# Dense neighbour sums in a graph network: all spans by the high half of the features, then all by the low half

### Which function is being tuned?

```python
# layer 0 (ARMA), twice, each in two steps; K = 3 stacks, 128 -> 256 -> 128 features
h = einsum(...)                                   # features times weights
msg = h[:, src, :] * norm[None, :, None]          # norm = dinv[src] * dinv[dst]
agg = segment_sum(swapaxes(msg, 0, 1), dst, n)    # sum over the edges into each node
...
# layer 1 (GCN, with self loops)
msgs = (x @ W)[src] * norm[:, None]
out = segment_sum(msgs, dst, n) + b
# layer 2: typed edges, not by the dense sums
...
# layer 3
neigh = segment_sum(x[src], dst, n)
out = neigh @ W_neigh.T + b_neigh + x @ W_self.T + b_self
```

### What was edited?

In each tile the loop over the two parts goes outside the loop over the seven spans. Before, the order is span 0 high, span 0 low, span 1 high, and so on; after, it is spans 0 to 6 high, then spans 0 to 6 low. The waits for VectorE's cast (`raised_too`) and for a drained bank (`evacuated`), and the neighbour sum's own term, stand in the high round; the signals that a span is summed and that the buffers are used stand in the low round. The one extra chance to make feature tiles in mid-tile moves from behind the fourth span to the end of the high round.

```diff
--- before.py
+++ after.py
@@ -1637,26 +1637,28 @@
 
                 if loops and t == NT - 1:
                     add_loops()
-                for g in range(SPANS):
-                    here = slice(wide(g).start, min(wide(g).start + WIDE, EVEN))
-                    if g == FIRST_SPANS:
-                        pe.wait_ge(raised_too, n + 1)
-                    if b and t == 0:
-                        pe.wait_ge(evacuated, (b - 1) * SPANS + g + 1)
-                    if own is not None and t == NT - 1:
-                        nc.tensor.matmul(ps[:, g, 0:wide(g).stop - wide(g).start], own[1], own[0][:, wide(g)],
-                                         start=False, stop=False)
-                    for part in range(HALVES):
+                for part in range(HALVES):
+                    for g in range(SPANS):
+                        here = slice(wide(g).start, min(wide(g).start + WIDE, EVEN))
+                        if part == 0 and g == FIRST_SPANS:
+                            pe.wait_ge(raised_too, n + 1)
+                        if part == 0 and b and t == 0:
+                            pe.wait_ge(evacuated, (b - 1) * SPANS + g + 1)
+                        if part == 0 and own is not None and t == NT - 1:
+                            nc.tensor.matmul(ps[:, g, 0:wide(g).stop - wide(g).start], own[1], own[0][:, wide(g)],
+                                             start=False, stop=False)
                         last = nc.tensor.matmul(ps[:, g, 0:here.stop - here.start], half(part),
                                                 counts[:, n % 2, here].bitcast(F32R), start=t == 0 and part == 0,
                                                 stop=t == NT - 1 and part == HALVES - 1)
-                    if t == NT - 1:
-                        last.then_inc(summed, 1)
-                    elif g == FIRST_SPANS - 1:
-                        last.then_inc(used_first, 1)
-                        tables_up_to(min(n + AHEAD, 2 * n + 3))
-                    elif g == SPANS - 1 and not loops:
-                        last.then_inc(used, 1)
+                        if part < HALVES - 1:
+                            if g == SPANS - 1 and t < NT - 1:
+                                tables_up_to(min(n + AHEAD, 2 * n + 3))
+                        elif t == NT - 1:
+                            last.then_inc(summed, 1)
+                        elif g == FIRST_SPANS - 1:
+                            last.then_inc(used_first, 1)
+                        elif g == SPANS - 1 and not loops:
+                            last.then_inc(used, 1)
                 if loops and t < NT - 1:
                     add_loops().then_inc(used, 1)
                 tables_up_to(min(n + 1 + AHEAD, 2 * n + 4))
```

### What did one profiled run look like?

How to read it: one execution, slowest core, us unless ns; L and a number is a source line. 1 busy time by engine, 2 the same in 40 slices (tenths; PEclk the granted TensorE clock), 3 DMA queues, 4 the chain that set the end, 5 groups by cost and what they waited for, 6 DMA issues and landing times. The chain is left out here.

```text
span 4260.4 us, 54185 instructions
## 1 busy us (share of the span) xinstructions
PE 3151.3 (74%) x15552; PEld 2507.9 (59%) x15554; DVE 2177.2 (51%) x3834; ACT 1410.3 (33%) x2732; POOL 1996.6 (47%) x2227
## 2 busy tenths in 40 slices
PE   6878665899999799998966878767683544444459
PEld 3545322779999596996735767655552533333348
DVE  8979996425544651556655555434363422222224
ACT  5949575556666663665200000000000000000015
POOL 4727221111111010110276777777756777777751
PEclk8989898999999899999985565555586855555559
DMA  4000156558888392984562222222263222222226
GB/s 168 5 1 1 51 200 200 204 191 293 290 290 286 136 309 92 315 286 175 197 235 67 54 54 53 53 53 54 53 242 122 53 53 53 53 53 53 53 67 209
DMA packets 170983, 572.68 MB, mean 134 GB/s; under 512 B 54368, under 2 KB 63937, under 8 KB 170380
## 3 DMA queue, kind: packets, MB, share of 16 engines
q1 hardware_dynamic: 90838, 396.53, 27.1%
q0 software_dynamic: 79536, 172.73, 14.0%
q10 hardware_dynamic: 390, 0.60, 0.0%
HBM read 405.92 MB, written 163.77 MB: 134 GB/s over the span
## 5 line engine op out<-in xcount | busy, mean ns | idle before, releaser
L2070 PE MATMUL ps_sum_rgcn<-gathered_rgcn,select_sum_rgcn 128*128 x3328 | 971.1, 439 | 570.3 <-SPq L1961 513.5
L2070 PEld LDWEIGHTS ps_sum_rgcn<-gathered_rgcn,select_sum_rgcn 128*128 128x128 f32 x3328 | 760.3, 307 | 637.0 <-issue 635.5
L1650 PE MATMUL ps_sum_arma<-pair_counts_f_sum_arma,parts_sum_arma 128*128 128x448 f32 (+1 forms) x3850 | 852.3, 373 | 14.3 <-ACT pair_counts_f_sum_arma L1691 13.6
L1986 POOL DMA_INDIRECT gathered_rgcn<-by_dst,row x782 | 739.1, 945 | 238.3 <-issue 214.9
L1650 PEld LDWEIGHTS ps_sum_arma<-pair_counts_f_sum_arma,parts_sum_arma 128*128 128x128 f32 x3850 | 708.3, 190 | 68.4 <-issue 15.1
L1986 POOL DMA_INDIRECT gathered_rgcn<-by_src,row x558 | 527.3, 945 | 199.4 <-issue 156.0
L2107 ACT COPY acc_rgcn<-ps_sum_rgcn 128x128 f32<-128x128 f32 x100 | 26.6, 266 | 1640.3 <-PE ps_sum_rgcn L2070 1640.3
L1529 POOL DMA_DIRECT2D rows<-parts_sum_arma x275 | 152.5, 555 | 884.9 <-DVE parts_sum_arma L1738 840.6
L2144 DVE TENSOR_TENSOR select_sum_rgcn<-one_hot_sum_rgcn,ps_coef_sum_rgcn 128x2048 f32<-128x2048 bf16 x52 | 118.9, 2287 | 575.6 <-PE ps_sum_rgcn L2070 575.5
L531 POOL DMA_INDIRECT scattered_rows<-record_sorts,to_row_sorts x254 | 244.0, 960 | 191.0 <-POOLq L199 114.2
L1995 PE MATMUL ps_turn_sum_rgcn<-ident,one_hot_sum_rgcn 128*128 128x128 bf16 x832 | 244.3, 301 | 79.3 <-DVE one_hot_sum_rgcn L2116 51.6
(11 more groups left out here) (466 smaller groups left out, 5132.5 us busy)
## 6 DMA issues: line engine op xcount, KB each, us to landing
blocks_arma_mid<-pairs SPq DMA_DIRECT2D x125, 800.0 KB, 6.3
axT_arma<-pairs SPq DMA_DIRECT2D x100, 800.0 KB, 6.2
pair_counts_arma_sum<-pairs SPq DMA_DIRECT2D x50, 800.0 KB, 6.2
rows<-parts_sum_arma POOLq DMA_DIRECT2D x275, 128.0 KB, 5.5
by_src<-rows_rgcn_tables SPq DMA_DIRECT2D x50, 576.0 KB, 3.8
by_dst<-rows_rgcn_tables SPq DMA_DIRECT2D x50, 576.0 KB, 3.6
exact<-whole_pairs SPq DMA_DIRECT2D x25, 800.0 KB, 3.3
pairs<-whole_pairs POOLq DMA_DIRECT2D x25, 800.0 KB, 5.2
```

Source lines behind the costliest of these rows:

```text
L1650: last = nc.tensor.matmul(ps[:, g, 0:here.stop - here.start], half(part), counts[:, n % 2, here].bitcast(F32R), start=t == 0 and part == 0 ...
L1986: nc.gpsimd.indirect_dma_start(got[:, n % PLACES, :], None, table, bass.IndirectOffsetOnAxis(ap=o.row[:, n % C:n % C + 1], axis=0)).then_i ...
L2070: nc.tensor.matmul(ps[:, bass.ds(slot, P)], select[:, parity, u, :], rows[:, bass.ds(place, D)], start=False, stop=False, skip_group_check ...
```

### What were the times without the change?

| | us |
|---|---|
| median of 3 runs | 4263.36 |
| lowest, highest | 4261.74, 4271.8 |
| profiled execution: time | 4261.65 |
| profiled execution: span | 4260.4 |
| PE busy (15552 matmuls) | 3151.3 |
| PEld busy (15554 weight loads) | 2507.9 |
| DVE busy | 2177.2 |
| ACT busy | 1410.3 |
| the matmuls of the changed line in the arma sums, x3850 | 852.3 busy, 373 ns mean |

### What was expected?

The prediction took TensorE's stream of matmuls as the bound where the change acts. Stalls at pass boundaries (11 us) and later drains at the sums' ends (6.6 us) added 17.6 us to 4263.4, giving 4281 us, range 4264 to 4292.

### What happened to the run time?

Run time went up by 0.66%.

| | before | after |
|---|---|---|
| median, us | 4263.23 (4 runs) | 4293.05 (4 runs) |
| lowest, highest | 4261.74, 4271.8 | 4286.2, 4300.72 |
| profiled execution: time, span | 4261.65, 4260.4 | 4286.2, 4284.9 |
| ratio | | 1.0066, 95% interval 1.0045 to 1.0088 |

The kernel became slower by 0.66%, 28 us by the ratio (19 to 38 us). The median is a microsecond above the range that was predicted, and the ratio times the median before, 4263.36 x 1.0066 = 4291.5 us, is at its upper end; the direction is as predicted, the size (17.6 us) was too small.

What follows compares the result with a forecast made beforehand.

Steps and rivals of the forecast that it cites:

- TensorE bounds the dense sums, and its matmuls keep their number and spacing: In the dense sums TensorE's matmul stream is the bound; no matmul or weight load removed, 4900 matmuls stay 0.21 us apart.
- The rival: In the 4900 dense matmuls, half the excess over 0.187 us comes back, 56 us, time about 4225; over 0.3% faster: 0.14.
- The stall at a pass boundary: Where a pass follows another in the arma sums, TensorE waits 1.4 us for the last span, 8 times: 11 us.
- The ends of the sums: At the ends of the six sums the drain starts up to 1.3 us later, uncovered: 6 to 7 us.
- The casts have slack enough: In the tiles, waits for casts stand 3 to 4 matmuls less favourably, but have over 2 us of slack.

### Why was the prediction right in direction and too small in size?

**The main cause.** A pass sums one set of features over 25 tiles of nodes into seven PSUM banks, one for each span of columns; VectorE then drains the banks, which takes about 3.8 us. The change is slower because this drain begins later while the next pass wants its banks sooner. Where one pass of a sum follows another, TensorE waits for the drain: the first tile of a later pass takes 4.65 instead of 3.27 to 3.32 us in the first arma sum, and 4.9 instead of 3.05 to 3.09 us in the two others, 12.2 us over the eight places. Where a sum ends, the next stage starts later: the four gaps between the first five sums are 8.0 us longer. These two are 20.2 of the 24.5 us between the profiled spans. Changing only the first and the last tile of each pass, 28 of 350 tiles, made the kernel slower by 0.57% (0.40 to 0.74%), and changing only the other 322 tiles by 0.19% (0.07 to 0.31%); the whole change costs 0.66% (0.45 to 0.88%).

**TensorE bounds the dense sums, and its matmuls keep their number and spacing.** Right, to within some ns. Matmuls and weight loads are 3850 each in the arma sums before and after. In the first arma sum a tile takes 3.30 us from start to start on average in either kernel once the first tiles of a pass are over, and 14 matmuls take 3.10 us against 3.07 to 3.12. The small rest was put at nothing: in four passes of the two other arma sums the steady tiles take 280.6 us together instead of 279.1.

**The rival, that changing weights or adding twice in a row into one bank costs something that the new order gives back (56 us of matmuls, for a time of about 4225 us with the drain's cost).** Wrong here. The median distance between the starts of two dense matmuls in the trace is 203 ns before, inside a pair that shares a bank and between two pairs alike, and 206 ns after; nothing came back. The Trainium skill, "TensorE: Matmul & The Clock Gate", section "Step-by-step: what each phase is for", says that the weight load of the next tile runs while the matmul of this one runs. By that rule a repeated load is already hidden and fewer changes of weights gain nothing; the trace agrees, with loads of 188 ns median under matmuls that start every 203 ns, and an unchanged number of loads.

**The stall at a pass boundary, 1.4 us at each of eight.** The mechanism was right and the size nearly: it is 1.36 us at the five boundaries of the first arma sum and 1.8 us at the three others, 12.2 us instead of 11. The term was taken from one boundary of the first sum, whose tiles last 3.30 us; the others' tiles last 3.05 us, so the next pass comes sooner, and the drain there begins 2.2 us after the last tile, not 2.0. The parts were separated. With the new order in the first tile of each pass alone, the banks are asked for sooner, and the eight first tiles take 7.9 us more; with it in the last tile alone, the sums are complete later, and they take 1.3 us more; with both, 11.1 us. They don't add up, because each alone first uses up the slack: in the first arma sum, before, the last bank was drained 5.3 us after the last tile of the pass began and wanted at about 5.8 us.

**The ends of the sums, 6 to 7 us.** Too small. The four gaps grew by 8.0 us in the change, and by 11.5 us with only the last tile changed. The drain's own delay is 1.2 us at each, as forecast; what was missed is TensorE's clock. In the change the gaps grew by 0.3, 1.4, 1.3 and 5.0 us: the first hardly, as TensorE's pause in it is 9.7 to 9.8 us either way, the second and third by little more than the drain's delay, and the fourth, ahead of the gcn sum, by much more. There TensorE is busy 56.7 instead of 52.9 us for the same 221 matmuls, as the granted clock is 0.86 and not 0.90, that is some 20 instead of 14 us at the lower level, 1.2 GHz; with the first and last tile changed, 217 matmuls take 57.7 us at 0.84. With only the last tile changed, TensorE pauses 2.98 instead of 1.77 us behind the first arma sum, and its granted clock in 3.5 us just behind the resumption is 0.57. Behind the same pause in the change, 2.96 us, the clock stays at 1.00. The Trainium skill, same page, section "Why this matters for your kernels", says to keep idle gaps between bursts of matmuls short, as TensorE falls back to the lower level after them. The traces agree in part: behind nine pauses of 1.72 to 1.77 us the clock never fell, behind nine of 2.95 to 2.98 us it fell at once five times, but behind none of the three in the change itself. That the longer pause causes the slow stretch, and that the change causes the longer slow stretch in its fourth gap, was not tested by itself, as no kernel changed the pause without the drain.

**The casts have slack enough.** True for the matmuls of the arma sums, which waited no longer for them (13.8 us, 3 times, against 13.6 us, 3 times). But the later cast is still felt through ScalarE: it casts before it makes the next feature tile ready, VectorE splits that tile before it drains, and so the drain begins 2.0 instead of 1.45 us after the last tile starts even where that last tile has the old order. The prediction had this delay in the change's drain, but not as a cost by itself: with only the middle tiles changed it adds 2.6 us at the boundaries. It also means that two delays coincide there. With only the last tile changed the first bank is complete later, and the drain begins after 1.9 us; with only the middle tiles changed the split is later, and it begins after 2.0 us in the first arma sum and 2.2 us in the others. In the change it begins after 2.0 and 2.2 us, so the split, not the late sum, is the last thing that the drain waits for.

**What stays open.** The trace gives 20 us for the two places, and the ratio gives 28 us with an interval from 19. The single profiled executions also differ where nothing was changed: the first dense matmul starts between 718.5 and 727.3 us. The profiled execution of the kernel after is also the fastest of its four, 7 us under their median. Whether the change has a further cost of some microseconds, by shifting when the clock falls in later stages, these runs can't tell. With only the middle tiles changed the kernel took 0.19% more, about 8 us (3 to 13 us), of which 2.6 us are seen at the boundaries and 1.5 us in the steady tiles of four passes.

### What carries over to other kernels?

When the order of two loops around accumulating matmuls is exchanged, count for each PSUM bank how many matmuls lie between its last one and its first one of the next round: here 12 became 6. At 0.21 us each that is an estimated 1.3 us instead of 2.5, and the drain of all seven banks takes 3.8 us. The order that groups by weights brought nothing here, where a matmul starts every 203 ns and the weight load under it takes 188 ns. If it is wanted for the bulk, the tiles beside a drain can keep the order that finishes and restarts the banks one by one; that took most of the loss away, but not all (0.19% left of 0.66%), as a signal that comes later in the middle tiles delays the drain too. And what comes after a stage's last matmul costs its delay and possibly a slow clock behind the pause.

### What did the runs show of the hardware?

With only the last tile of each pass changed, a pause of TensorE that grew from 1.77 to 2.98 us was followed by 3.5 us at a granted clock of 0.57, and its next 14 matmuls started every 0.47 instead of 0.36 us; 1.2 us of delay turned into more. This is not certain to happen: of nine pauses of 2.95 to 2.98 us in three kernels five were followed by such a fall and four were not, and of nine pauses of 1.72 to 1.77 us in three others none was. A matmul of fp32r with 448 columns started every 203 to 206 ns at granted clock 1.00, whether the one before it had the same weights, the same bank, or neither.
